# The third flag's sums in another place and bank, and the last chunk's last layer in another order of products

## The edit

The sums of the third flag are written to `main[1]` instead of `side[3]`. They are multiplied behind tile 6 of chunk 0's h1 (with a wait until tile 5 of the same bank is read) instead of behind tile 3; ScalarE sets the flag there too, and the queries no longer wait for it. On VectorE, in chunk 0, the last of the sums of low bits (`flag_sums(1)`) goes from before the normalization of chunk 1's features to behind the lo parts of these features. In the last chunk the last layer's products are put in another order: before, input tiles 0 to 6 for token tiles 0, 1 and 2, then input tile 7 for these, then token tile 3; after, token tile 0 up to input tile 6, three input tiles of token tile 1, the last of token tile 0, the rest of token tile 1, token tile 2, token tile 3.

```diff
@@ -232,7 +232,7 @@
 
         block = ctx.enter_context(nc.Block())
 
-        flag_psum = [main[0], side[3], side[3]]
+        flag_psum = [main[0], side[3], main[1]]
 
         def read_flag(eng, flag, stage):
             eng.wait_ge(low_flag_set, stage + 1)
@@ -595,8 +595,6 @@
                 for k in range(DT):
                     high(col(xT_hi, k), col(x_feat, k), feat_normed, DT * f + k + 1, xT_hi_set)
                 h(1, 2, 3)
-                if isinstance(f, int) and f == 0:
-                    set_flag(2)
                 h(1, 4)
                 for e in range(DT):
                     high(col(qT_hi, e), side[2 + e][:, :], q_psum, DT * a + e + 1, q_hi_set,
@@ -605,6 +603,8 @@
                 for i in range(2):
                     high(col(v_hi, i), side[i][:, :], v_psum, 2 * f + i + 1, v_hi_set)
                 h(1, 6)
+                if isinstance(f, int) and f == 0:
+                    set_flag(2)
                 softmax(a, 0)
                 softmax(a, 1)
                 h(1, 7)
@@ -948,16 +948,14 @@
                             finish_out(f, j - 1)
                     finish_out(f, TT - 1)
                     return
-                if second:
-                    flag_sums(1)
-                    h(1, 1)
                 norm_feat(f, a)
-                if not second:
-                    h(1, 1)
+                h(1, 1)
                 for k in range(DT):
                     low(col(xT_lo, k), col(x_feat, k), col(xT_hi, k), xT_hi_set,
                         DT * f + k + 1, xT_lo_set)
-                if not second:
+                if second:
+                    flag_sums(1)
+                else:
                     keep_resid(f)
                 h(1, 2, 3)
                 h(1, 4)
@@ -1049,7 +1047,6 @@
             def queries(f):
                 if isinstance(f, int):
                     pe.wait_ge(dense_lo_set, 1)
-                    pe.wait_ge(low_flag_set, 3)
                 pe.wait_ge(xT_lo_set, DT * f + DT)
                 for e in range(DT):
                     for k in range(DT):
@@ -1195,13 +1192,14 @@
             def to_scores(f, a, full):
                 for o in range(HEAD, 4):
                     hidden(f, 1, o, full)
-                if isinstance(f, int) and f == 0:
-                    sum_low_sums(2)
                 hidden(f, 1, 4, full)
                 queries(f)
                 hidden(f, 1, 5, full)
                 values()
                 hidden(f, 1, 6, full)
+                if isinstance(f, int) and f == 0:
+                    pe.wait_ge(hi_set[1], 6)
+                    sum_low_sums(2)
                 scores(f, 0)
                 scores(f, 1)
                 hidden(f, 1, 7, full)
@@ -1234,7 +1232,14 @@
                     hidden(f, 1, o, full)
                 for o in range(HT):
                     hidden(f, 2, o, full)
-                last_layers(f, full)
+
+
+                last_layer(f, 0, full, range(HT - 1))
+                last_layer(f, 1, full, range(3))
+                last_layer(f, 0, full, range(HT - 1, HT))
+                last_layer(f, 1, full, range(3, HT))
+                last_layer(f, 2, full)
+                last_layer(f, 3, full)
 
             def half_transposed(n, h, bank, done):
                 pe.wait_ge(normed[n], 2 * h + 2)
```

## The program it belongs to

```
x = x + layernorm(attention(layernorm(x)))        # causal, one head, qk and ov are 256x256
h = silu(x' @ w1.T * s) * (x' @ w2.T * s)         # x' = layernorm(x), 256 -> 1024
h = gelu(h @ h1.T * s)                            # 1024 -> 1024
h = gelu(h @ h2.T * s)                            # 1024 -> 1024
x = x + layernorm(h @ w3.T * s)                   # 1024 -> 256
```

## The kernel as it stood

| what | value |
|---|---|
| time, median of 3 runs (lowest to highest) | 785.13 us (784.88 to 785.24) |
| time of the profiled execution | 784.81 us |
| its span in the profile | 782.8 us |
| PE (TensorE matmul) busy | 770.3 us, 98% of the span |
| DVE (VectorE) busy | 483.6 us, 62% |
| ACT (ScalarE) busy | 399.0 us, 51% |
| POOL (GpSimd) busy | 104.9 us, 13% |
| chain that ended last | PE 94%, DVE 3%, ACT 1%, issue 1% |
| load of the rows of means, `x_rows`, of chunk 1 | issued at 51.05 us; median 3.6 us to landing over the 7 chunks |
| TensorE's granted clock, mean | 0.997 of full speed |

### Its profile

One profiled execution on the slowest core, in us unless ns is written; L12 is line 12 of the kernel. 1 busy time (PEld: TensorE's weight loads), 2 busy tenths in 40 slices (PEclk: granted clock), 3 DMA queues, 4 the chain that ended last, 5 costly groups with the idle time before them and its releaser, 6 DMA issues.

```text
span 782.8 us, 10918 instructions
## 1 busy us (share of the span) xinstructions
PE 770.3 (98%) x3998; PEld 659.0 (84%) x3998; DVE 483.6 (62%) x1139; ACT 399.0 (51%) x632; POOL 104.9 (13%) x134
## 2 busy tenths in 40 slices
PE   8999999999999999999999999999999999999996
PEld 7887888888888888888888888888888888888885
DVE  4887368933788338873388634895358943685114
ACT  5674834547355562556536364364734538344331
POOL 4735010200112001110002101020010200101001
PEclk9999999999999999999999999999999999999998
DMA  9820000100002000020010100001000100000000
GB/s 345 334 81 0 1 28 28 55 27 1 28 28 81 0 0 27 27 80 0 15 38 27 54 0 27 27 29 51 0 27 27 54 27 0 0 0 28 0 1 28
DMA packets 18295, 31.94 MB, mean 41 GB/s; under 512 B 2016, under 2 KB 13920, under 8 KB 16864
## 3 DMA queue, kind: packets, MB, share of 16 engines
q1 hardware_dynamic: 17424, 30.83, 11.0%
q10 hardware_dynamic: 848, 0.80, 0.3%
HBM read 27.41 MB, written 4.22 MB: 40 GB/s over the span
## 4 chain that ended last, share of the span: by engine, by line
PE 94%; DVE 3%; ACT 1%; issue 1%; DMA 0%; POOL 0%; POOLq 0%; DVEq 0%; ACTq 0%
PE main L1142 57%; PE main L1111 13%; PE side L1030 4%; PE side L1032 4%; PE side L1159 4%; PE side L1031 4%; PE main L1159 4%; PE side L1084 1%; PE main L1330 1%; ACT hid_new L512 1%; PE side L1330 1%; PE side L1252 0%; PE side L1287 0%; DMA x_tok<-in_x 0%; DVE hid_lo L647 0%
## 5 line engine op out<-in xcount | busy, mean ns | idle before, releaser
L1142 PE MATMUL main<-hid_hi,w 128*128 128x512 f32 x1024 | 400.3, 391 | 0.0
L1142 PE MATMUL main<-hid_lo,w 128*128 128x512 f32 x1024 | 399.1, 390 | 0.0
L647 DVE TENSOR_TENSOR hid_lo<-hid_new,hid_hi 128x512 fp32r<-128x512 f32 x128 | 97.6, 764 | 235.5 <-ACT hid_hi L486 235.3
L1142 PEld LDWEIGHTS main<-hid_lo,w 128*128 128x128 f32 x1024 | 192.4, 188 | 39.2
L1142 PEld LDWEIGHTS main<-hid_hi,w 128*128 128x128 f32 x1024 | 192.4, 188 | 38.6
L486 ACT ACTIVATE hid_new<-main,scales 128x512 f32<-128x512 f32 x128 | 88.2, 689 | 243.5 <-PE main L1142 241.8
L486 ACT ACTIVATE hid_hi<-main,scales 128x512 fp32r<-128x512 f32 x128 | 87.2, 682 | 0.0
L1111 PE MATMUL main<-fT_lo,w 128*128 128x512 f32 x224 | 87.2, 389 | 0.0
L1111 PE MATMUL main<-fT_hi,w 128*128 128x512 f32 x224 | 87.2, 389 | 0.0
L459 ACT ACTIVATE gated<-main,scales 128x512 f32<-128x512 f32 x56 | 38.6, 690 | 47.5 <-PE main L1111 47.5
L368 POOL TENSOR_TENSOR att_rstd<-att_var_eps,neg_half 128x2 f32<-128x2 f32 x16 | 11.1, 693 | 346.2 <-DVE att_var_eps L797 346.2
(11 more groups left out here) (158 smaller groups left out, 1073.7 us busy)
## 6 DMA issues: line engine op xcount, KB each, us to landing
w_raw<-in_h SPq DMA_DIRECT2D x8, 1024.0 KB, 19.6
n_tok<-in_x SPq DMA_DIRECT2D x7, 512.0 KB, 3.8
x_feat<-in_xT SPq DMA_DIRECT2D x7, 512.0 KB, 3.7
x_rows<-rows_kept SPq DMA_DIRECT2D x7, 512.0 KB, 3.6
x_tok<-in_x SPq DMA_DIRECT2D x7, 512.0 KB, 3.8
out<-y_tok SPq DMA_DIRECT2D x7, 512.0 KB, 2.9
w_raw<-in_w SPq DMA_DIRECT2D x3, 1024.0 KB, 10.6
x_tok<-in_x SPq DMA_DIRECT2D x1, 256.0 KB, 3.1
```

The lines of the kernel that those rows point to most:

```text
L647: ins = dve.tensor_tensor(dst, src, hi.bitcast(fp32), ALU.subtract)
L1142: last = pe.matmul(main[o % 4][:, :], w_tile(f"h{n}", k, o * P, P), x, start=start, stop=stop)
```

## Timing with the edit

The kernel now needs 0.54% less time.

The changed kernel takes 780.99 us (median of 5 runs, 780.58 to 781.11); the kernel before takes 785.13 us (median of 5 runs, 784.88 to 785.81). The ratio is 0.9946 with a 95% interval of 0.9931 to 0.9960, so 4.1 us or 0.5% less. The profiled execution took 781.11 us with a span of 779.0 us (784.81 and 782.8 before).

The account below looks back on a forecast made before the run. The prediction took TensorE, 98% busy, to bound the kernel nearly everywhere; 1.7 us at the flag plus 2.6 us at the end gave 4.3 us, from 785.13 to 780.8 us, range 780.2 to 782.0.

Parts of the forecast that it names:

- The first term: Ahead of chunk 1's queries: the wait for the third flag goes, 1.7 us less.
- the second: At the kernel's end: VectorE's four serial layernorms begin sooner, so the whole tail moves by 2.6 us.
- The flag's wait of 1.7 us goes: Chunk 1's first query, at 65.37 before, no longer waits for the third flag; about 1.7 us are saved.
- The lo parts of the features are ready in time because VectorE's 2.28 us sum comes behind them: Ahead of chunk 1's queries: lo parts end near 61.4, before tile 5 would end at about 63.0.
- The flag's small products cost as much in one place as in the other: On TensorE in chunk 0's h1: moving these products behind tile 6 is worth nothing by itself.
- The tail moves by 2.6 us because token tile 0 is complete with the 22nd instead of the 44th product: Last chunk's last layer: token tile 0 completes 22 x 0.12 = 2.6 us sooner, moving the whole tail by 2.6.
- The last lo input of token tile 0 is just in time: Last chunk's last layer: this input, ready at 769.41, is in time for the 22nd product at about 769.74.
- The strongest way to no gain: Earlier casts delay VectorE's moved sum and lo parts; TensorE waits some 3 us before the moved sums, giving 783.8 us.

Follow-up runs that it names:

- the flag part alone: The changed kernel with the last chunk's last layer put back in its old order: 783.46 us beside 785.14 for the kernel before, ratio 0.9978.

## Looking back

### Why the prediction was right

It foretold 780.8 us from 1.7 us at the flag and 2.6 us at the end; measured were 780.99 us. The first term came out at its size in the times (1.7 us), the second in the traces (2.64 us; in the times 2.2, with an interval from 1.3 to 3.2). The main cause of the 4.1 us: TensorE no longer waits for the third flag ahead of chunk 1's queries (1.7 us, measured with that part alone), and VectorE's layernorm chain at the end starts 2.64 us sooner behind the last layer's first product.

1. *The flag's wait of 1.7 us goes.* Right. Before, the first query of chunk 1 started 1.94 us behind the h1 product ahead of it, with 1.55 us of idle time that ended with ScalarE's write of the flag; after, it follows 0.22 us behind and waits for nothing. With the flag part alone the kernel took 783.46 us against 785.14, 1.7 us less, so no later wait gave the gain back. Why the flag came so late stands in two rows of the kernel before, the small products on TensorE and the copy on ScalarE that makes the flag:

```profile
59.23 0.74 PE L1170 MATMUL side<-low_sum,ones 128*1 128x1 f32 x24
...
65.12 0.14 ACT L523 ACTIVATE low_flag<-side 1x1 f32<-1x1 f32 x1
```

The products were done at 59.97 and the copy takes 0.14 us, but in ScalarE's order it stood behind the hi parts of the features, for which ScalarE sat idle 5.57 us until VectorE had finished the first of them, and behind the outputs of tiles 2 and 3. An earlier place for the copy might have removed the wait as well; that was not run.

2. *The lo parts of the features are ready in time because VectorE's 2.28 us sum comes behind them.* Right, and needed. They ended at 61.82 (the prediction's 61.4 on the clock of the kernel before, whose execution was 0.38 us ahead), 1.3 us ahead of the first query at 63.13. With the sum put back in front of them and all else as in the changed kernel, the queries waited 0.92 us for the lo parts, and the kernel took 782.04 us against 780.99.

3. *The flag's small products cost as much in one place as in the other.* Right: 24 products in 0.74 us, ahead of tile 4 before and behind tile 6 after, and in both places 0.99 us from the start of the product ahead of them to the start of the one behind. With only the bank and the place of the wait changed, the products staying behind tile 3, the kernel took 783.59 us, 1.55 us less than before. In that kernel ScalarE wrote the flag as late as before, at 65.18, and nothing waited for it. So the cause of the first gain is that the sums no longer share the queries' bank, which had turned the flag's way through ScalarE into a wait of TensorE; the new place itself adds at most a few tenths.

4. *The tail moves by 2.6 us because token tile 0 is complete with the 22nd instead of the 44th product.* Right: from the last layer's first product to VectorE's first read it was 5.54 us before and 2.90 after, 2.64 less. By the traces this is the larger part; the times (2.2 against 1.7 us, with intervals of 1.3 to 3.2 and 1.0 to 2.4) do not tell the two apart. (The 772.76 at which the prediction has token tile 0 complete is VectorE's read; the product itself ended at 772.65.) TensorE's 64 products take 7.55 us from first to last start in both orders; what sets the end is VectorE's layernorm chain over four token tiles, which ran without a pause from its first read in both kernels (reads at 768.79, 770.31, 772.21 and 774.12 after, each 0.4 us behind the last product of its token tile from the second on), so its end moves as its start does, both by 3.97 us. With the new order alone the kernel took 782.93 us, 2.2 us less than before (interval 1.3 to 3.2), and its trace has the same 2.90 us. Part of what is missing to 2.64 lies in the last store: from VectorE's last instruction to the end of the span it was 2.70 us in that trace, 2.30 in the changed kernel, 2.13 in the kernel before. The cause of that is open.

5. *The last lo input of token tile 0 is just in time.* Right: it ended at 768.08, the product that reads it started at 768.40. The three input tiles of token tile 1 that are put in between are 6 products at 0.12 us, 0.72 us; without them the product would have come at 767.68, ahead of its input (worked out, not run).

6. *The strongest way to no gain, GpSimd's weight casts holding up VectorE.* Half of the mechanism is there, and it cost nothing. The casts began at 61.88 instead of 63.73. They did not hold up VectorE's moved sum, which took 2.28 us as before. They did hold up the lo parts behind it, of which three took 6.83 us in a row, but beside the casts the same three took 6.64 us in the kernel before too, so the change added little. Tile 5, on which the moved sums wait, had been read by 70.95, and the sums came to their turn at 76.10, with 5 us to spare.

What the prediction did not have are small things. In the profiled executions the way from the first layer to the first score became 1.97 us shorter (1.72 of it the wait) and the way from the last layer's first product to VectorE's first read 2.64, together 4.61. The changed kernel's execution lost 0.38 us before any changed work starts, 0.26 between the first score and the last layer, without a wait that the profile names, and 0.17 in the last store, so that the spans differ by 3.8 us. Most of the 0.26 is not the change's: the kernel before with only the new order of the last layer, whose code is that of the kernel before up to there, took 689.09 us for this stretch, beside 688.86 in the kernel before and 689.12 in the changed kernel.

### What to carry to other kernels

A bank that a side result shares with the main work turns the side result's whole way (sum, copy, semaphore) into a wait of the main engine, and how long that is depends on how late the copy stands in the order of the engine that makes it. Ask who else writes the bank before moving work around, and then look at what the next condition behind the removed wait is: here it would have taken 0.92 us of the 1.7. At the end of a kernel whose last stage is a serial chain on another engine, order the last products so that the first link is complete as early as its inputs allow, and fill the time until its last input arrives with products of the next link. TensorE's total work and its end may stay the same, and the kernel still ends earlier.

### What the runs showed of the hardware

While GpSimd cast weights in SBUF, VectorE's subtraction of two SBUF tensors was slowed about threefold, and two other kinds of VectorE instruction were not. The groups of DVE (count, busy us, mean ns) in the changed kernel, first in the stretch of the casts, 61.8 to 72.6, then from 77 to 200:

```profile
L647 DVE TENSOR_TENSOR hid_lo<-hid_new,hid_hi 128x512 fp32r<-128x512 f32 x4 | 8.0, 2042 | 0.0
L761 DVE TENSOR_REDUCE low_sum<-w_raw 128x1 f32<-128x2048 uint16 x1 | 2.3, 2283 | 0.0
L649 DVE SCALAR_TENSOR_TENSOR qT_lo<-side,qT_hi 128x512 fp32r<-128x512 f32 x2 | 1.3, 676 | 0.0
...
L647 DVE TENSOR_TENSOR hid_lo<-hid_new,hid_hi 128x512 fp32r<-128x512 f32 x22 | 15.8, 718 | 46.9 <-ACT hid_hi L486 46.9
```

The same subtraction takes 2042 ns on average beside the casts and 718 ns later. The first three of the four took about 2.3 us each, about as long as one cast (2172 ns on average); the fourth outlasted the casts and took 1.18. The sum, with one SBUF input, took 2.28 us beside the casts and 2.28 us without them in the kernel before; the instruction with one input in PSUM took 676 ns beside the casts and 692 later. So the sum lost nothing by its new place beside the casts.

The Trainium skill says in "GPSIMD Engine Reference", section "8. Key points", that GpSimd shares its SBUF interfaces with VectorE and contends with VectorE instructions that have two SBUF inputs or run in a two-port mode. The trace agrees, with a factor of 2.8 (2042 / 718) for two SBUF inputs and no slowing of the other two kinds.

The start of the program varies between single executions of kernels whose code is the same up to there. The timelines of PE in the kernel before and in the changed kernel, the first four transposes:

```profile
6.85 0.65 PE L1244 MATMUL main<-ident,n_tok 128*128 128x128 f32 x4 [0.36 <-DVE n_tok L680]
```

```profile
6.82 1.12 PE L1249 MATMUL main<-ident,n_tok 128*128 128x128 f32 x4
```

The same four took 0.65 and 1.12 us, and the 0.38 us by which the changed kernel's profiled execution is behind at the first layer are there once these and the products next to them are done. The granted clock was 1.00 of full speed (2.4 GHz) from 6 to 9 us in both, so it does not tell them apart; the cause is open. In the six kernels profiled, the first layer began between 27.58 and 28.74 us; a difference of a few tenths of a microsecond between single executions of this kernel says nothing.
